# Second scan state: y completed on TensorE, decision work and projection earlier, first query ahead of the FFN down product

## The chip, the cores and the metric

The kernel runs on all 8 cores of one Trainium2 chip. Each core computes two of the sixteen batches by itself; nothing passes between the cores. The time is device microseconds of the slowest core. Lower is better.

## The reference

A batch is a 512 x 128 fp32 tensor. Two blocks follow one another, each with two residual branches on the same normalised input:

```
xn = layernorm(x)
x  = x + attention(xn) + ffn_fp4(xn)        # 8 query heads, one shared K and V; FFN of width 352 with FP4 rounding
xn = layernorm(x)
x  = x + mamba(xn) + moe(xn)                # selective scan, 16 states, 256 channels; 8 experts, top 2
```

The Mamba branch takes a layernorm of its input again, projects to xi and z (256 channels each), runs a causal convolution of four taps and a silu over xi (this is xs), and projects xs to delta, B and C. For each of the 16 states n it computes `h[t] = exp(delta[t] * A[n]) * h[t-1] + delta[t] * B[n, t] * xs[t]`, and sums `y = sum over n of C[n, t] * h[t] + D * xs`. Then `y * silu(z)` goes through the output projection. The MoE branch decides per token on two experts and weights the expert outputs `W3 (silu(W1 x) * (W2 x))`.

## The kernel before, in words

A batch lies with its 512 tokens as four tiles of 128, or, after a transposition, with channels on partitions and 512 tokens as columns. The 256 inner channels are two halves of 128 x 512. A PSUM bank holds one 128 x 512 fp32 result. `LG` are banks 0 and 1, `pair` is banks 3 and 4 (`YA` and `H1` are its halves), `YB` is bank 5, `H2` bank 6, `TP` banks 2 and 7.

The order of the work is written out by hand as lists of pieces, which every engine walks in the same order, doing only its own part of each piece; semaphores join the engines. There are three lists. `one_a` is the attention and FFN of the first batch. `both` is the attention and FFN of the second batch, with the Mamba and MoE branches of the first batch between its steps. `one_b` is the rest of the first batch and then Mamba and MoE of the second ("last") batch. Before the result of a piece is used, the engine waits; while it waits, nothing behind it on that engine starts.

In `one_a` a step `s` of the attention takes one tile of one query: `a1(s)` makes the logits on TensorE and the exponentials on ScalarE, `a2(s)` the row maximum on VectorE, the transposes of an earlier tile and, seven steps later, the product with the values (PV). The FFN's down product (L1177) stands at step `DOWN_AT`. The second batch's normalisation stands behind the steps `NORM_AFTER`; its last piece is the turn of the normalised input (`a_turn_x`), which leaves `xnT_hi` (ScalarE, L785) and `xnT_lo` (VectorE, L1588). Behind the last step stand `a_epi1` (L1642, the copy of the attention's sum), `a_query` (the first query of the second batch: three fp32r products on TensorE, a high part on ScalarE, a low part on VectorE), `a_epi2` (transposes, and the residual L1649) and `x1_stats`.

`one_b` has two parts. The tuple `TAIL` orders the passage: the last states of the first batch (`s1_n`, `s2_n`: decays on ScalarE; on VectorE the addition to y, the scan L1821, the product with B L1828, the product with C L1832), and the last batch's way up to its scan. Of this way, `g_copy`, `g_first`, `g_second`, `gexp` and `weights` decide on the experts (VectorE, with one tanh on ScalarE, L867, between `g_second` and `weights`); `xi`, `xpad`, `taps_1` to `taps_3`, `conv_tanh` and `xs` are the convolution; `xp` (L1261) projects xs to B and C, `bc` (L890) copies them to SBUF, from where SyncE writes 32 rows to DRAM and reads each back to all 128 partitions; `dt`, `soft` and `delta` make delta and u = delta * xs. Between them stand the expert pieces: `w1` a W1 product with its silu on ScalarE, `w2` a W2 product, `mg` the gate product on VectorE, `w3` a W3 product; `xa` scales the tokens for one expert (ScalarE) and turns them (TensorE), `xb` copies the turned tile to `xw_tail`.

Then follow 16 rounds `k`, with `s1`, `s2`, `w3`, `w2`, `mg` and `xw` (an `xa` or an `xb`) in the order `STATE`. In the last batch the additions to y are products with the identity on TensorE (`y_halves`, L1382), which begin with the skip `D * xs` (`b_skip`, L953 and L1371); the decay is written to the banks of `pair` (L911), whose column 0 must be zero (L1751); the products with B of states 1 to 15 are GpSimd's. `END` orders what is left: the last half states, the last tile of the last two W3 products (`b_last_tile`, L1340), the expert sum (L1859), the gate (L1848), the output product and the store.

In the first batch the additions to y are VectorE's (half 0) and GpSimd's (half 1) for states 0 to 12, and VectorE's alone (L1798, both halves) for 13 to 15. `gate_y` (L1854) multiplies y by silu(z), `b_out` (L1404) is its output product, `b_epi2` copies it, `b_epi3` turns it and adds the residual (L1840).

## Time and profile before

| | us |
|---|---|
| time, two runs | 414.8 and 417.46, median 416.13 |
| profiled execution | 414.5 |
| its span on the slowest core (core 3) | 412.5 |
| spans of the eight cores | 406.9 to 412.5 |

| engine | busy us | share |
|---|---|---|
| TensorE (PE) | 348.0 | 84% |
| VectorE (DVE) | 318.2 | 77% |
| ScalarE (ACT) | 229.1 | 56% |
| GpSimd (POOL) | 142.8 | 35% |

The profile is of one execution, on its slowest core. Times are counted from the span's start. A busy share is a mean over stages with different limits. The three lists of the kernel are stages: `one_a` up to about 120 us, `both` up to about 270, `one_b` behind it.

### The profile page before, as it was taken

What the parts mean: (1) busy time and instruction counts of PE and PEld (TensorE: products, weight loads), DVE (VectorE), ACT (ScalarE), POOL (GpSimd) and SP (SyncE); (2) the same over time, 40 slices, a digit from 0 to 9 for tenths busy, and PEclk for the clock granted to TensorE, in tenths of its full rate; (3) what the DMA queues carried; (4) which work ended last, traced back from release to release, by engine and by line L of the source; (5) the groups of instructions that cost most, each with busy time, mean ns of one, the idle gap of its engine ahead of it and who ended that gap; (6) DMA issues with size and microseconds to landing.
All of it is one profiled execution on the core that took longest, in us unless ns stands there. A gap on an engine that the chain in (4) does not pass through costs nothing.

```text
span 412.5 us, 3874 instructions; the slowest of 8 cores (406.9 to 412.5 us)
## 1 busy us (share of the span) xinstructions
PE 348.0 (84%) x1197; PEld 193.2 (47%) x1197; DVE 318.2 (77%) x507; ACT 229.1 (56%) x441; POOL 142.8 (35%) x99
## 2 busy tenths in 40 slices
PE   2788899997988969898797998838995767999987
PEld 2455566655646544554554553314431223443435
DVE  2498355876147685598798899999869949999996
ACT  0566776775636765967667685261572563445330
POOL 2037132479302014136212123132201008888860
PEclk9898999998999998999899999957996888999999
DMA  7910000000000001901213122721101087546400
GB/s 198 315 40 3 7 19 2 0 0 2 0 0 3 0 0 33 205 0 51 76 46 84 52 76 57 121 77 52 51 0 51 2 159 174 155 122 134 102 0 27
DMA packets 13492, 25.76 MB, mean 62 GB/s; under 512 B 1688, under 2 KB 3032, under 8 KB 13088
## 3 DMA queue, kind: packets, MB, share of 16 engines
q1 hardware_dynamic: 12416, 24.85, 24.0%
q10 hardware_dynamic: 1056, 0.67, 0.6%
q8 instruction: 10, 0.16, 0.2%
q14 instruction: 10, 0.08, 0.1%
HBM read 24.84 MB, written 0.67 MB: 62 GB/s over the span
## 4 chain that ended last, share of the span: by engine, by line
PE 38%; DVE 31%; ACT 9%; issue 8%; DMA 7%; POOL 4%; ACTq 1%; DVEq 0%; SPq 0%
DVE hst L1821 11%; PE bank L1184 7%; PE bank L1279 5%; PE bank L1107 3%; DVE hst L1832 3%; DMA hb<-in_w_down 3%; DVE m_g L1763 3%; DVE neg_max L1622 2%; PE bank L1099 2%; PE bank L1382 2%; PE bank L1100 2%; PE bank L1101 2%; DMA Pb<-rows 2%; PE bank L1325 2%; ACT Pb L828 2%
## 5 line engine op out<-in xcount | busy, mean ns | idle before, releaser
L1184 PE MATMUL bank<-PT,VO 128*128 128x512 f32 x128 | 66.7, 611 | 2.7 <-ACT PT L780 2.7
L1622 DVE TENSOR_REDUCE neg_max<-bank 128x1 f32<-128x512 f32 x64 | 43.7, 684 | 24.3 <-PE bank L1101 23.7
L828 ACT ACTIVATE Pb<-bank,neg_max 128x512 f32<-128x512 f32 x64 | 44.4, 694 | 17.3 <-DVE neg_max L1622 17.2
L1099 PE MATMUL bank<-xnT_hi,GT_hi 128*128 128x512 f32 x64 | 42.9, 670 | 9.2 <-ACT Pb L828 8.2
L675 POOL TENSOR_TENSOR xs<-xs,hst 128x512 f32<-128x512 f32 x13 | 16.5, 1270 | 95.9 <-DVE hst L1832 95.9
L1107 PE MATMUL bank<-ident,Pb 128*128 128x128 f32 x256 | 39.9, 280 | 8.3 <-DVE GT_lo L1588 4.3
L662 POOL TENSOR_TENSOR Pb<-Pb,rsum 128x512 f32<-128x512 f32 x20 | 23.9, 1193 | 59.1 <-DVE rsum L1627 59.1
L1107 PEld LDWEIGHTS bank<-ident,Pb 128*128 128x128 f32 x256 | 32.0, 144 | 25.1 <-issue 15.9
L780 ACT ACTIVATE PT<-bank 128x512 f32<-128x512 f32 x64 | 38.2, 597 | 3.7 <-PE bank L1107 3.5
L1382 PE MATMUL bank<-hst,ident 128*128 128x512 f32 x64 | 32.4, 626 | 4.8 <-DVE hst L1832 4.5
L911 ACT ACTIVATE bank<-delta,A_c 128x1022 f32<-128x1022 f32 x16 | 17.9, 1118 | 32.4 <-DVE hst L1821 32.4
L1821 DVE TENSOR_TENSOR_SCAN hst<-bank,dBx 128x1024 f32<-128x1024 f32 x15 | 34.2, 2282 | 0.1
L685 POOL TENSOR_TENSOR dBx<-u,BCs 128x1024 f32<-128x1024 f32 x9 | 30.6, 3396 | 5.9 <-DVE hst L1821 5.9
L837 ACT ACTIVATE Pb<-Pb,rsum 128x512 f32<-128x512 f32 x44 | 32.1, 729 | 0.0
L1832 DVE TENSOR_TENSOR hst<-hst,BCs 128x1024 f32<-128x1024 f32 x25 | 30.5, 1219 | 0.3
L685 POOL TENSOR_TENSOR dBx<-u,Pb 128x1024 f32<-128x1024 f32 x6 | 19.3, 3224 | 31.1 <-DVE dBx L1828 27.8
L1821 DVE TENSOR_TENSOR_SCAN hst<-dA,dBx 128x1024 f32<-128x1024 f32 x12 | 30.1, 2505 | 0.0
L1100 PE MATMUL bank<-xnT_lo,GT_hi 128*128 128x512 f32 x64 | 25.9, 404 | 0.0
L1101 PE MATMUL bank<-xnT_hi,GT_lo 128*128 128x512 f32 x64 | 25.7, 402 | 0.0
L1099 PEld LDWEIGHTS bank<-xnT_hi,GT_hi 128*128 128x128 f32 x64 | 12.6, 197 | 25.6 <-issue 15.9
L1184 PEld LDWEIGHTS bank<-PT,VO 128*128 128x128 f32 x128 | 20.4, 195 | 7.7 <-issue 7.1
L1325 PE MATMUL bank<-m_g,W3T 128*128 128x512 f32 x36 | 20.3, 648 | 3.6 <-DVE m_g L1763 3.6
(269 smaller groups left out, 712.8 us busy)
## 6 DMA issues: line engine op xcount, KB each, us to landing
BCs<-rows SPq DMA_DIRECT2D x25, 512.0 KB, 4.9
Pb<-rows SPq DMA_DIRECT2D x7, 512.0 KB, 5.2
wB<-rows SPq DMA_DIRECT2D x8, 256.0 KB, 3.3
W1T<-in_W SPq DMA_DIRECT2D x1, 1024.0 KB, 8.9
W2T<-in_W SPq DMA_DIRECT2D x1, 1024.0 KB, 12.3
W3T<-in_W SPq DMA_DIRECT2D x1, 1024.0 KB, 14.5
VO<-in_attn_q SPq DMA_DIRECT2D x1, 576.0 KB, 6.4
VO<-in_attn_o SPq DMA_DIRECT2D x1, 576.0 KB, 7.6
```

The source lines that it names most:

```text
L685: pool.tensor_tensor(dBx[:, k % 2], u[:], bc_of(k, b)[:, 0:1, :].broadcast_to([P, NHALF, S]), ALU.mult).then_inc(dBx_ready.sem, 1)
L780: act.activation(dst, part(tp_bank(use, a)), ACT.Copy).then_inc(tp_sem(use, a), 1)
L828: act.activation(Pb[:, p % 4, :], lg_bank(f"s{p}", a)[:], ACT.Exp, bias=neg_max[:, p % 4:p % 4 + 1], accum_out=psum_row[:, p % 4:p % 4 + 1 ...
L1099: pe.matmul(q, lhs_hi, rhs_hi, start=True, stop=False)
L1100: pe.matmul(q, lhs_hi, rhs_lo, start=False, stop=False)
L1101: return pe.matmul(q, lhs_lo, rhs_hi, start=False, stop=True)
L1107: ins = pe.transpose(q[:, t * P:(t + 1) * P], src(t), ident[:])
L1184: ins = pe.matmul(YA[:], VO[:, m, h * P:(h + 1) * P], PT[:, h % 2, m, :], start=(h == 0 and m == 0), stop=(h == NH - 1 and m == NT - 1))
L1382: pe.matmul(Y_tail[m][:], ident[:], hst[:, k % 2, m, :], start=False, stop=(k == NS - 1)).then_inc(summed, 1)
L1622: dve.tensor_reduce(neg_max[:, s % 4:s % 4 + 1], lg_bank(f"s{s}", a)[:], AX.X, ALU.max, negate=True).then_inc(max_ready.sem, 1)
L1821: dve.tensor_tensor_scan(flat(hst[:, k % 2]), flat(dA_of(k, b)), flat(dBx[:, k % 2]), 0.0, ALU.mult, ALU.add).then_inc(scan_done.sem, 1)
L1832: dve.tensor_tensor(hst[:, k % 2], hst[:, k % 2], bc_of(k, b)[:, 1:2, :].broadcast_to([P, NHALF, S]), ALU.mult).then_inc(hC_ready.sem, 1)
```

## The change

Five edits, in the order of the diff.

- `one_a`: `a_query` of the second batch moves from behind the last step to step 36, and the FFN down product from step 34 to 37. TensorE has the turn of the second batch's input at step 35, then one PV product, the query, the down product and two PV products.
- The rounds of `one_b`: the last batch's first two W2 products (`w2` 4 and 5) go from rounds 0 and 1 into `TAIL`. The skip goes from behind `w2` of round 1 to behind `s1` of round 2 (ScalarE: behind the second decay). `b_epi3` stands right behind `s2` of round 1, ahead of that round's gate product. `xa` 2 to 7 and `xb` 2 to 7 come a round later; the turn of expert 1 uses `YA` instead of a bank of `LG`.
- `TAIL`: `g_second` and `gexp` go ahead of the third `mg` and of `w1` units 8 to 11. The third `w3` goes ahead of those. `xa0` and `xb0` stand two `w1` units earlier; `xp` and `bc` go ahead of `xa1`.
- `PE_ADDS = 14`: the additions to the first batch's y of states 14 and 15 go from VectorE to TensorE. `y_completes` writes xs (which holds y so far) to `pair` by the identity, then adds the two states. The gate reads `pair`. Column 0 of `pair` is set to zero behind the gate, not behind `delta`.
- `END`: the last tile's four products stand between the two halves of the last state on TensorE, and the expert sum between the two halves of the gate on VectorE.

```diff
-DOWN_AT = 34
-NORM_AFTER = (21, 22, 28, 29, 30, 31, 35)
+DOWN_AT = 37
+NORM_AFTER = (21, 22, 28, 29, 30, 31, 35, 36)
...
-UNITS_FROM = {"w2": 0, "mg": 1, "w3": 2}
-OUT_AT = {"b_epi3": 1}
+UNITS_FROM = {"w2": 2, "mg": 1, "w3": 2}
...
-SKIP_AFTER = ("w2", 1)
+SKIP_AFTER = ("s1", 2)
...
-END = (("s1", 16), "mg", ("s2", 16), ("b_experts", 0), "w3", "w3", ("s2", 17), ("b_last_tile", 0), ("b_gate", 0),
+END = (("s1", 16), "mg", ("s2", 16), ("b_experts", 0), "w3", "w3", ("s2", 17), ("b_gate", 0),
...
+PE_ADDS = 14
...
-        "z", "w3", "w2", "mg", "w3", "w2", "w1", "w1", "g_copy", "g_first", "taps_1", "w1", "w1", "mg", "w3", "ztanh", "w1", "w1",
-        "g_second", "gexp", "taps_2", "w1", "w1", "taps_3", "conv_tanh", "weights", "s2_13", "w1", "w1", "mg", "w3", "w1", "w1",
-        "xa0", "sz", "w1", "w1", "xb0", "xa1", "soft_set", "xs", "xp", "xb1", "dt", "bc", "soft", "s2_14", "s2_15", "s2_16",
-        "s2_17", "delta", "u", "b_epi1", "b_out")
+        "z", "w3", "w2", "mg", "w3", "w2", "g_copy", "g_first", "w1", "w1", "taps_1", "g_second", "gexp", "mg", "w3", "w1", "w1",
+        "ztanh", "taps_2", "w1", "w1", "taps_3", "conv_tanh", "weights", "s2_13", "w1", "w1", "mg", "w3", "w1", "w1", "xa0", "sz",
+        "xb0", "w1", "w1", "xs", "xp", "bc", "xa1", "dt", "w1", "w1", "xb1", "soft_set", "soft", "s2_14", "s2_15", "w2", "w2",
+        "s2_16", "s2_17", "delta", "u", "b_epi1", "b_out")
...
-            one_a += [(w, 1) for w, at in zip((*NORM, "a_turn_x"), NORM_AFTER) if at == s]
-        one_a += [("a_epi1", 0), ("a_query", 1), ("a_epi2", 0), ("x1_stats", 0), ("x1_norm", 0)]
+            one_a += [(w, 1) for w, at in zip((*NORM, "a_turn_x", "a_query"), NORM_AFTER) if at == s]
+        one_a += [("a_epi1", 0), ("a_epi2", 0), ("x1_stats", 0), ("x1_norm", 0)]
...
+                    one_b += [("b_epi3", "before")] * ((part, k) == ("s2", 1))
                 elif part == "xw":
-                    one_b += [(("xb", "xa")[k % 2], (k + 1) // 2 + 1)] * (k > 0 and (k + 1) // 2 + 1 < NE)
+                    one_b += [(("xa", "xb")[k % 2], k // 2 + 1)] * (k > 1 and k // 2 + 1 < NE)
...
+            def y_completes(k, b):
+                if k == PE_ADDS:
+                    pe.wait_ge(y_summed.sem, y_summed.now(b, PE_ADDS))
+                    pe.wait_ge(xw_copied, 2)
+                    pe.wait_ge(h1_free.sem, h1_free.now(LAST, h1_at(LAST, "xp")))
+                    for m in range(NHALF):
+                        pe.matmul(pair[:, m, :], ident[:], xs_of(b)[:, m, :], start=True, stop=False)
+                pe.wait_ge(hC_ready.sem, hC_ready.now(b, k + 1))
+                for m in range(NHALF):
+                    ins = pe.matmul(pair[:, m, :], ident[:], hst[:, k % 2, m, :], start=False, stop=(k == NS - 1))
+                ins.then_inc(y_completed, 1)
...
                     if k == NS - 1 and m:
+                        b_last_tile(b)
                         pe.wait_ge(hC_ready.sem, hC_ready.now(b, k + 1))
...
-                if n >= 2 and b < LAST:
+                if 2 <= n < PE_ADDS + 2 and b < LAST:
...
             def gate_y(b):
-                dve.wait_ge(y_added.sem, y_added.now(b, POOL_ADDS))
-                dve.wait_ge(y_summed.sem, y_summed.now(b, NS))
-                dve.tensor_tensor(flat(yz_of(b)), flat(xs_of(b)), flat(sz_of(b)), ALU.mult).then_inc(yz_ready.sem, 1)
+                dve.wait_ge(y_completed, NS - PE_ADDS)
+                dve.tensor_tensor(flat(yz_of(b)), flat(pair), flat(sz_of(b)), ALU.mult).then_inc(yz_ready.sem, 1)
+                dve.wait_ge(yz_ready.sem, yz_ready.now(b, 1))
+                dve.memset(pair[:, :, 0:1], 0.0).then_inc(decay_zeroed, 1)
```

## Rows read from the trace of the kernel before

**Rows 1.** Spans of the cores, with mean granted TensorE clock.

```profile
core 2: 406.9 us, clock 0.950
core 3: 412.5 us, clock 0.942
```

**Rows 2.** Chain of waits, 320 to 343 us: start, length, what.

```profile
324.86 3.52 PE bank L1261 x4
...
328.47 0.59 ACT bc_rows L890
329.08 1.64 DMA rows<-bc_rows
330.73 8.53 DMA Pb<-rows
...
340.68 2.30 DVE hst L1821
```

**Rows 3.** Timeline of VectorE, 300 to 356 us: start, length, line, tiles, [idle before].

```profile
305.67 0.17 DVE L1728 TENSOR_SCALAR gs<-gs 128x4 f32<-128x4 f32 x1 [3.81 <-ACT gs L867]
...
314.36 0.68 DVE L1795 TENSOR_TENSOR xs<-xs,hst 128x512 f32<-128x512 f32 x1
...
329.96 1.22 DVE L1798 TENSOR_TENSOR xs<-xs,hst 128x1024 f32<-128x1024 f32 x1
...
331.13 1.36 DVE L1745 TENSOR_TENSOR u<-delta,PT 128x512 f32<-128x512 f32 x2
...
332.61 1.22 DVE L1854 TENSOR_TENSOR xs<-xs,sz 128x1024 f32<-128x1024 f32 x1
...
344.74 0.68 DVE L1840 TENSOR_TENSOR wB<-bank,x 128x512 f32<-128x512 f32 x1
...
345.34 2.28 DVE L1821 TENSOR_TENSOR_SCAN hst<-bank,dBx 128x1024 f32<-128x1024 f32 x1
...
353.45 2.28 DVE L1821 TENSOR_TENSOR_SCAN hst<-bank,dBx 128x1024 f32<-128x1024 f32 x1
```

**Rows 4.** Timeline of ScalarE, 300 to 340 us.

```profile
300.56 0.60 ACT L931 ACTIVATE hb<-bank 128x512 f32<-128x512 f32 x1 [0.26 <-PE bank L1279]
...
307.25 1.05 ACT L877 ACTIVATE dA<-PT 128x1024 f32<-128x1024 f32 x1
...
318.18 1.26 ACT L941 ACTIVATE m_s<-xn,gl 128x128 f32<-128x128 f32 x4
...
325.47 0.60 ACT L947 ACTIVATE VO<-bank 128x512 f32<-128x512 f32 x1
...
337.11 1.32 ACT L953 ACTIVATE PT<-PT,cols_c 128x512 f32<-128x512 f32 x2
```

**Rows 5.** Timeline of TensorE, 328 to 331 us.

```profile
328.30 1.98 PE L1255 MATMUL bank<-PT,dtT 128*128 128x512 f32 x4
```

**Rows 6.** Busy time by stretch: length, PE, PEld, DVE, ACT, POOL, clock, DMA, GB/s.

```profile
267.10:270.40 3.30, 0.00 (x0) 0.00 (x0) 3.30 (x4) 3.30 (x4) 0.00 (x0) 0.96 0.02 6
270.40:280.60 10.20, 6.29 (x11) 3.08 (x12) 9.54 (x22) 4.79 (x5) 3.51 (x3) 0.51 0.29 78
...
324.80:328.30 3.50, 3.50 (x6) 0.52 (x5) 3.47 (x3) 1.25 (x2) 0.00 (x0) 0.52 0.00 0
```

**Rows 7.** The page's costliest groups, the last batch's decays.

```profile
L911 ACT ACTIVATE bank<-delta,A_c 128x1022 f32<-128x1022 f32 x16 | 17.9, 1118 | 32.4 <-DVE hst L1821 32.4
```

**Rows 8.** Chain of waits, 114 to 119 us.

```profile
114.84 0.44 PE bank L1107 x4
...
117.85 0.23 PE bank L1099
```

**Rows 9.** Timeline, 115 to 121 us.

```profile
115.94 0.69 DVE L1588 TENSOR_TENSOR xnT_lo<-bank,xnT_hi 128x512 fp32r<-128x512 f32 x1 [7.73 <-ACT xnT_hi L785]
...
119.82 0.68 DVE L1649 TENSOR_TENSOR x<-bank,xres 128x512 f32<-128x512 f32 x1
```

**Rows 10.** Chain of waits, 401 to 412 us.

```profile
407.70 0.45 PE bank L1340 x4
```

More of the change, by code:

```diff
@@ L193, in program @@
                 one_b += [("b_skip", 0)] * ((part, k) == SKIP_AFTER)
-            one_b += [("b_epi3", "before")] * (OUT_AT["b_epi3"] == k)
         for p in END:
@@ L400, in program @@
         experts_turned, experts_added, out_product = plain("experts_turned"), plain("experts_added"), plain("out_product")
+        y_completed = plain("y_completed")
         gates_full, gates_copied = plain("gates_full"), plain("gates_copied")
@@ L946, in xb @@
                 act.wait_ge(xw_turned, e + 1)
-                act.activation(xw_tail[:, e, :], (LG[0] if e else YA)[:], ACT.Copy).then_inc(xw_copied, 1)
+                act.activation(xw_tail[:, e, :], (LG[0] if e > 1 else YA)[:], ACT.Copy).then_inc(xw_copied, 1)
             def b_skip(b):
@@ L1350, in xa @@
                 pe.wait_ge(xw_scaled, e + 1)
-                if e == 1:
+                if e == 2:
                     pe.wait_ge(t1_free[0], (MOVED + NU) // 2)
@@ L1354, in xa @@
                     pe.wait_ge(xw_copied, e)
-                bank = LG[0] if e else YA
+                bank = LG[0] if e > 1 else YA
                 for t in range(NT):
@@ L1428, in walk @@
                         late_w2(n)
+                    elif kind == "s2_before" and PE_ADDS < n <= NS:
+                        y_completes(n - 1, b - 1)
                     elif kind == "w3":
@@ L1747, in b_pro @@
                     dve.wait_ge(u_ready.sem, u_ready.now(b, NHALF))
-                    if b == LAST:
-                        dve.wait_ge(h1_free.sem, h1_free.now(b, h1_at(b, "xp")))
-                        dve.wait_ge(xw_copied, 1)
-                        dve.memset(pair[:, :, 0:1], 0.0).then_inc(decay_zeroed, 1)
-                    else:
+                    if b < LAST:
                         for m in range(NHALF):
@@ L1844, in b_gate @@
             def b_gate(b):
-                b_experts(b)
                 for m, summed in enumerate((y0_summed, y1_summed)):
+                    if m:
+                        b_experts(b)
                     dve.wait_ge(summed, NS)
```

## The prediction

> **What bounds the kernel now.** I read the cores first [rows 1]: all eight run one program, their spans differ by 5.6 us, and core 3, the slowest, is the one profiled. Next the chain of waits over the passage from the first batch to the second one's scans. The last batch's B and C projection (L1261) ends late, ScalarE copies it out, its rows go to DRAM and come back to all partitions, and the first scan starts at 340.68 [rows 2]. Then each engine's timeline over that stretch. VectorE has a stop of 3.81 us ahead of L1728, waiting for one small tanh, then works to 332.61 + 1.22 = 333.83, and waits until 339.26 for the transfer [rows 2, 3]. ScalarE has that tanh behind four more expert evictions [rows 4]. TensorE has the projection behind the turn of expert 1, which waits for ScalarE's scaling. At full clock four records of 512 columns take 1.98 us with their start [rows 5], 0.43 each when they follow one another, so 0.86 per 128x512 product; the projection took 3.52 [rows 2]. The granted clock by stretch says why [rows 6]: it ran at half, 1.2 GHz. In the same rows TensorE ran 10.2 us at half after 3.3 us without a matmul.
>
> From the second scan, at 345.34, the change leaves every state's scan, product with C and gate product on VectorE, and they set the pace. So the gain is read at that scan, plus the two ends.
>
> **The tail's order.** Decision part two goes ahead of the third gate product, and the tanh ahead of expert units 8 to 11. The tanh can then follow the eviction that ends at 300.56 + 0.60 = 301.16, so L1728 starts at about 301.4 instead of 305.67: 4.27 earlier. Behind it VectorE has no idle time up to L1795 at 314.36 [rows 3], which becomes 310.1. Two covers: VectorE was done with the taps at 301.86 (305.67 less 3.81) with the second decision and the third gate among them, and still has the same work; so 301.4 may be 301.9, 0.5 lost at most. ScalarE's convolution tanh ended at 308.30 [rows 4] and is now two evictions earlier; VectorE asks for it at 309.
> VectorE's rest of the first batch ran from 314.36 to 329.96; without one addition of 1.22 (below) it ends at 324.5.
> On TensorE the third unit's W3 product can now start at 307.95, two expert products follow (310.7), their evictions (311.3), ScalarE's scaling of 1.26 (312.5), four transposes (0.44), two expert products (314.7), then the projection, 1.98: 316.6. ScalarE's copy ends at 317.2 instead of 329.06. With 1.64 and even the long 8.53 of [rows 2] the rows are there at 327.4, ahead of the gate (332.1, below): the transfer leaves the path. SP issues the same transfers in the same order.
> Expert 1's turn comes next: scaling (318.5), turn and delta product (321.0), two expert products (322.6), eviction and copy to xw_tail, 0.60 each: 323.8. The product with delta ended 6.4 us behind that copy (326.07 to 332.49, [rows 3, 4]); at the same distance it ends at 330.2, still hidden, and less stands between the two now.
>
> **TensorE's additions.** Removed: two VectorE additions of 1.22 [rows 3]. Added on TensorE: xs and states 14 and 15 by the identity, six products; and two W2 products of the last batch move ahead of state 15's. The first of them waits for the second copy to xw_tail (323.8); eight products of 0.86 and 0.16 of drain give 330.85. This is the wait that replaces the transfer. Then comes the gate, 1024 columns, now read from PSUM. No row has that form: L1840 reads a bank and took 0.68, L1795 reads SBUF alone and took 0.68 [rows 3], so I take L1854's 1.22: 332.1.
> The Trainium skill (VectorE: DVE Perf Modes, The TRN2 errata) counts 62 cycles more per VectorE instruction for a PSUM source than for SBUF; by it the gate, and the sum, would be 0.06 us worse. The two rows show no such difference.
> The memset now stands behind the gate, so ScalarE's first decay (1.12, [rows 7]) starts at 332.2, beside VectorE's first product with B. From the landed rows to the scan that product took 1.42 [rows 2]: first scan 333.5. Nothing else is queued on VectorE behind the waiting gate. The second scan came 4.66 after the first, with a gate product and the first batch's residual (0.68 each) between; both are still there: 338.2 against 345.34. **Term: -7.1.** With all eight products at half clock it is 6.9 less, -0.2; with nothing behind the product of delta left to wait for, -7.8.
>
> **The skip's place.** It moves behind the second decay on ScalarE. TensorE gets the skip's two products no longer before the first scan but 4.1 us after its start (scan 2.30, decay 1.12, half of 1.32). Then come state 0's two, W3 with its identity, one W2, a turn and state 1's two: 4.1 + 1.7 + 1.7 + 1.7 + 0.9 + 0.4 + 1.7 = 12.2. The fourth scan, 12.77 after the first (353.45, [rows 3]), waits for the last of these. At full clock 0.5 is to spare. But between the first batch's output product and the skip TensorE has only one turn, which is the kind of pause that [rows 6] show ahead of half speed; one spell of 3.5 us, as in its third row, costs 1.7, of which 1.2 reaches the scan. **Term: +0.9** (0 to 2.3, the spell over all six first products). The expert turns one state later cost nothing: W2 of expert 2 is read first at state 4, a state behind its copy; without that cover, one copy, 0.6.
>
> **The front.** The first query of the second attention goes ahead of the FFN down product and two PV products. The same TensorE work stands there, but the query needs xnT_hi and xnT_lo. The turn started 0.16 before 114.84 [rows 8] and xnT_lo ended at 116.63 [rows 9]: 1.95 later. Between lie only the turn (0.44) and one PV product (0.86), so TensorE idles 0.65, with the down product queued behind. The last PV ends later by that and by the query (0.71, three records like the one at 117.85): 1.36. From there the copy and the transposes need 1.45 to L1649, where it was 1.93 because the query's low part stood on VectorE in between. Net 0.9; statistics, norm and the first maximum hang on L1649 in VectorE's order. **Term: +0.9** (0.2 without the idle time, 1.4 if nothing is won back).
>
> **The end.** The last tile's four records (0.45, [rows 10]) move into the wait for the last half state, whose product then starts 0.15 later. **-0.3** (0 to -0.5).
>
> **Sum.** -7.1 + 0.9 + 0.9 - 0.3, and 0.6 for a spell of half clock (1.7) in one of three cases around the y products: -5.0. The profiled execution took 414.5 (span 412.5 and 2.0 around it): 409.5. Both runs shown (414.8 and 417.46, median 416.13) lie above it, so I take **409.8**.
>
> **Rivals.**
> *Faster.* No spell of half clock, and a front that costs 0.2: -7.1 + 0.2 - 0.3, so 407.3. For it: in my order TensorE pauses no longer than 1.9 us before the gate. Against: the slowest of eight cores sets the time. Chance 0.22.
> *Little left.* One spell in the y products (+1.7), one at the skip (+1.2), front 1.4: -3.1, so 411.4, and up to 414 with one more spell or two. Chance 0.17.
> *Slower.* TensorE falls to 1.2 GHz by the delta product and stays there until the fourth scan: y +6.9, skip +2.3, front +0.9, end -0.3: -7.1 + 9.8, so 417.2. It decides once about 13 us are at half; the longest in [rows 6] is 10.2, behind 3.3 us with no matmul at all. That the additions make this stretch denser speaks against it. Chance 0.06.
> The Trainium skill has a rule on its side (TensorE: Matmul & The Clock Gate, What's actually happening): throttled is the default state and activity releases it. By that rule, with which [rows 6] agree, each pause in the order puts its successors at risk.
> *Not what it says.* The order moves core 3, but another core sets the time. Core 2 ended 5.6 us earlier [rows 1], so a gain of 5.0 fits above even a core that gains nothing; no case of its own.
>
> The forecast, 408 to 411, has 0.55. The range, 405.5 to 414.3, takes in the faster case, with 1.8 us below it (a third of the spread of the cores, which is drawn anew), and the one with little left. A measurement tells about 2% from no change, here below 407.8 or above 424.5: faster 0.20, nearly all of it the faster rival; same 0.78; slower 0.02, the tail of the slower one.
>
> **What would show it.** The tanh of L867 near 301; the copy of B and C near 317, with its rows landed before the gate; VectorE idle ahead of the gate with TensorE's y as releaser; the first scan near 333.5 plus the front's shift, the fourth 12.8 to 14 after it; L1649 0.9 later; the last tile ahead of the last state product. I am wrong if the gate waits for delta or a transfer, if y runs at half throughout, or if a state in the loop takes longer than before.

## The result, and the profile after

| | before | after |
|---|---|---|
| time, median of the runs | 416.15 (11 runs, 414.80 to 417.46) | 412.81 (12 runs, 411.27 to 415.48) |
| ratio of after to before, 95% interval | | 0.9922 [0.9901, 0.9943] |
| profiled execution, its slowest core | core 3, 412.5 [rows 1] | core 0, 411.2 |

The change makes the kernel 0.8% faster, 2.4 to 4.1 us. The forecast was 409.8, 1.5% faster: right in sign and inside its range (405.5 to 414.3), but outside the band that it held likeliest (408 to 411), and it promised nearly twice the gain. All ratios here compare executions in which all cores ran undisturbed; in some executions of any of these kernels the cores of one die or more have a lower granted clock and take some per cent longer.

Most line numbers of the changed kernel are 3 higher on TensorE and ScalarE (16 or 17 behind the new function) and 15 to 19 higher on VectorE: the scan is L1836 (before L1821), the decision's L1728 is L1747, the gate product L1854 is L1869, the residual add L1649 is L1668, the B and C projection L1261 is L1264. The cores first, the slowest and the fastest:

```profile
core 0: 411.2 us, clock 0.947
...
core 6: 407.0 us, clock 0.962
```

VectorE on the slowest core, core 0, which answers to [rows 3]: start, length, line, tiles, and in brackets the idle time before and what ended it.

```profile
303.48 0.17 DVE L1747 TENSOR_SCALAR gs<-gs 128x4 f32<-128x4 f32 x1 [1.39 <-ACT gs L870]
...
330.13 1.36 DVE L1764 TENSOR_TENSOR u<-delta,PT 128x512 f32<-128x512 f32 x2 [3.66 <-ACT delta L886]
335.32 1.23 DVE L1869 TENSOR_TENSOR xs<-bank,sz 128x1024 f32<-128x1024 f32 x1 [3.83 <-PE bank L1378]
...
336.66 1.22 DVE L1843 TENSOR_TENSOR dBx<-u,Pb 128x1024 f32<-128x1024 f32 x1
337.99 2.29 DVE L1836 TENSOR_TENSOR_SCAN hst<-bank,dBx 128x1024 f32<-128x1024 f32 x1
...
342.65 2.28 DVE L1836 TENSOR_TENSOR_SCAN hst<-bank,dBx 128x1024 f32<-128x1024 f32 x1
...
347.72 2.29 DVE L1836 TENSOR_TENSOR_SCAN hst<-bank,dBx 128x1024 f32<-128x1024 f32 x1 [0.93 <-PE bank L1399]
...
352.45 2.29 DVE L1836 TENSOR_TENSOR_SCAN hst<-bank,dBx 128x1024 f32<-128x1024 f32 x1 [0.58 <-PE bank L1399]
```

The transfer of B and C has left this stretch: the product with B (L1843) follows the gate at once, where VectorE had waited 5.4 us for the rows. In its place stand the two waits in front: 3.66 us for delta and 3.83 us for TensorE's y (L1378). And the third and fourth scan now wait for TensorE's y products in the state loop (L1399), which they did not before. The chain of waits of the same core says why these are late: start, length, what.

```profile
321.76 3.00 PE bank L1258 x4
324.76 2.13 PE bank L1282 x4
326.89 1.22 issue
328.11 1.95 PE bank L1375 x4
330.06 1.72 PE bank L1378 x4
331.78 1.72 PE bank L1317 x4
333.50 1.73 PE bank L1378 x4
...
342.22 3.46 PE bank L1387 x4
345.68 1.91 PE bank L1399 x4
```

L1258 is the delta product, for the most part at half clock on this core (3.00; on six of the eight 1.72). Then come two expert products, a pause, xs, state 14, two W2 products (L1317) and state 15, all in one queue. The pause ends with ScalarE's second copy to `xw_tail`, for which the xs product has to wait:

```profile
327.42 0.59 ACT L950 ACTIVATE VO<-bank 128x512 f32<-128x512 f32 x1
```

L1387 is the skip: 3.46 us for four records that take 1.7 at full clock; the granted clock over it is 0.55.

As one profile shows one execution, I read the passage as distances on VectorE on all eight cores, from the timelines. Means of the eight cores, us:

| distance | before | after | difference |
|---|---|---|---|
| first attention: last maximum to residual add | 14.01 | 15.13 | +1.1 |
| second attention: last maximum to the copy of the result | 16.17 | 17.36 | +1.2 |
| residual add to the decision's weights (L1728, now L1747) | 35.9 | 30.7 | -5.2 |
| weights to the end of xs | 8.8 | 8.8 | 0 |
| end of xs to first scan | 24.7 | 24.3 | -0.4 |
| first to second scan | 5.7 | 4.7 | -1.0 |
| second to fourth scan | 8.1 | 10.1 | +1.9 |
| half state to the last addition of the output | 6.68 | 6.39 | -0.3 |

The attention rows, and the last, agree on the cores to 0.02 us in each kernel; the tail's vary by what clock a core was granted (end of xs to first scan: 20.5 to 26.9 before, 23.7 to 25.7 after). The sum is -2.7, near the -3.3 of the times. The mean spans of the two profiles differ by 1.5 only: the stretches that are left out, in which no edit stands, were 1.3 longer in the changed kernel's profile, and in either kernel they differ by more than that from core to core. (The profiled execution of the kernel before, 414.5, was also 1.65 below its median.)

### The profile page after: what moved, and what is told of

Its sections match the earlier page's. It is cut to its first block, busy times and chain, and to the rows that moved or that the text cites. A ratio compares the mean times of both kernels' runs of the same rounds, so it can differ in the third digit from the quotient of the medians.

```text
span 411.2 us, 3894 instructions; the slowest of 8 cores (407.0 to 411.2 us)
## 1 busy us (share of the span) xinstructions
PE 351.5 (85%) x1209; PEld 195.4 (48%) x1209; DVE 316.5 (77%) x505; ACT 228.9 (56%) x441; POOL 142.9 (35%) x99
## 4 chain that ended last, share of the span: by engine, by line
PE 44%; DVE 27%; ACT 11%; issue 7%; DMA 5%; POOL 4%; ACTq 1%; DVEq 0%; SPq 0%
DVE hst L1836 10%; PE bank L1187 7%; PE bank L1282 5%; PE bank L1110 4%; DMA hb<-in_w_down 3%; PE bank L1399 3%; DVE m_g L1778 3%; DVE hst L1847 2%; PE bank L1317 2%; PE bank L1102 2%; DVE neg_max L1641 2%; ACT Pb L831 2%; PE bank L1104 2%; PE bank L1103 2%; PE bank L1328 2%
## 5 line engine op out<-in xcount | busy, mean ns | idle before, releaser
L1187 PE MATMUL bank<-PT,VO 128*128 128x512 f32 x128 | 67.9, 618 | 3.7 <-ACT PT L783 3.7
L783 ACT ACTIVATE PT<-bank 128x512 f32<-128x512 f32 x64 | 38.2, 597 | 3.6 <-PE bank L1110 3.5
L1836 DVE TENSOR_TENSOR_SCAN hst<-bank,dBx 128x1024 f32<-128x1024 f32 x15 | 34.3, 2283 | 1.6 <-PE bank L1399 1.5
L1399 PE MATMUL bank<-hst,ident 128*128 128x512 f32 x64 | 31.4, 610 | 1.8 <-DVE hst L1847 1.8
L840 ACT ACTIVATE Pb<-Pb,rsum 128x512 f32<-128x512 f32 x44 | 32.1, 729 | 0.0
L1847 DVE TENSOR_TENSOR hst<-hst,BCs 128x1024 f32<-128x1024 f32 x25 | 30.5, 1219 | 0.3
L688 POOL TENSOR_TENSOR dBx<-u,Pb 128x1024 f32<-128x1024 f32 x6 | 19.3, 3222 | 31.2 <-DVE dBx L1843 27.3
L1836 DVE TENSOR_TENSOR_SCAN hst<-dA,dBx 128x1024 f32<-128x1024 f32 x12 | 30.1, 2504 | 0.0
L1103 PE MATMUL bank<-xnT_lo,GT_hi 128*128 128x512 f32 x64 | 25.3, 396 | 0.0
L1187 PEld LDWEIGHTS bank<-PT,VO 128*128 128x128 f32 x128 | 20.5, 198 | 8.0 <-issue 5.2
L922 ACT ACTIVATE m_th<-bank 128x512 f32<-128x512 f32 x12 | 7.2, 597 | 27.6 <-PE bank L1282 27.6
```

Of the source, the lines that this page charges most:

```text
L688: pool.tensor_tensor(dBx[:, k % 2], u[:], bc_of(k, b)[:, 0:1, :].broadcast_to([P, NHALF, S]), ALU.mult).then_inc(dBx_ready.sem, 1)
L783: act.activation(dst, part(tp_bank(use, a)), ACT.Copy).then_inc(tp_sem(use, a), 1)
L1103: pe.matmul(q, lhs_hi, rhs_lo, start=False, stop=False)
L1187: ins = pe.matmul(YA[:], VO[:, m, h * P:(h + 1) * P], PT[:, h % 2, m, :], start=(h == 0 and m == 0), stop=(h == NH - 1 and m == NT - 1))
L1399: pe.matmul(Y_tail[m][:], ident[:], hst[:, k % 2, m, :], start=False, stop=(k == NS - 1)).then_inc(summed, 1)
L1836: dve.tensor_tensor_scan(flat(hst[:, k % 2]), flat(dA_of(k, b)), flat(dBx[:, k % 2]), 0.0, ALU.mult, ALU.add).then_inc(scan_done.sem, 1)
```

## The experiments

**Three undos, and all of them together.** The theory: the tail's order is a gain that three other parts of the change partly spend. Each undo puts one part back as it was.

The front:

```
-DOWN_AT = 37
+DOWN_AT = 34
-NORM_AFTER = (21, 22, 28, 29, 30, 31, 35, 36)
+NORM_AFTER = (21, 22, 28, 29, 30, 31, 35)
...
-one_a += [("a_epi1", 0), ("a_epi2", 0), ...
+one_a += [("a_epi1", 0), ("a_query", 1), ("a_epi2", 0), ...
```

> The changed kernel with the front alone put back: the first query of the second attention behind the last PV product, the FFN down product at step 34 in both attentions. Theory: the new front costs 0.9 us ahead of the first batch's residual (TensorE waits for the low part of the turned input) and, since the step number of the down product holds for both attentions, 1.2 us at the end of the second one, where the copy of the attention's sum came 17.36 us after the last row maximum instead of 16.17 on all eight cores. Both vanish: about 2.1 us below the changed kernel, some 410.7, 0.987 of the kernel before; copy 16.17 after the last maximum. Rival: the second attention's end is bound by VectorE's queue and the 1.2 us came from the transfers, which landed later in that profile: then the distance stays near 17.4 and the time falls by 0.9 at most.

Measured: 14.01 and 16.17 us on the two attention distances, on all cores but one, which shows 17.87 in the second (two of its products behind a pause of 1.99 us took 1.84 and 1.91, 1.02 on core 0). Two comparable executions took 408.83 and 410.13 us, against 413.88 to 416.12 for the kernel before; there is no ratio. The front cost something, and twice: in the first attention as forecast, and in the second, which the forecast had left out. In the first, TensorE waits for the query's low part with the down product queued behind (the changed kernel, core 0):

```profile
110.95 0.50 PE L1102 MATMUL bank<-xnT_hi,Wqk_hi 128*128 128x512 f32 x1 [0.55 <-DVE xnT_lo L1607]
```

The second has another reason. There `DOWN_AT` moves the down product as well, but no query comes ahead of it. TensorE's timeline of the second attention in the changed kernel:

```profile
256.45 1.98 PE L1187 MATMUL bank<-PT,VO 128*128 128x512 f32 x4 [0.91 <-ACT PT L783]
...
260.85 2.74 PE L1180 MATMUL bank<-hqT,wdT 128*128 128x512 f32 x6
263.42 1.88 PE L1187 MATMUL bank<-PT,VO 128*128 128x512 f32 x4
```

and with the front undone:

```profile
254.15 2.74 PE L1180 MATMUL bank<-hqT,wdT 128*128 128x512 f32 x6
256.73 2.74 PE L1187 MATMUL bank<-PT,VO 128*128 128x512 f32 x6
```

The down product (L1180) used to stand where TensorE waits for the last transposed probabilities. Moved to a later step, it leaves 0.91 us of idle time ahead of the PV products (L1187) and takes its own time behind them.

The skip:

```
-SKIP_AFTER = ("s1", 2)
+SKIP_AFTER = ("w2", 1)
```

> The changed kernel with the skip put back ahead of the second decay (behind round 1). Theory: the skip's two products on TensorE, 4.1 us after the first scan's start and after a pause that halves the clock, hold state 0's and state 1's y and with them the third and fourth scan. Put back, the second to third scan takes 4.06 us instead of 4.9 to 6.3, the third to fourth 4.06 instead of 4.73: 1.6 to 2.9 us less, about 410.8, 0.987 of before. Rival: the later expert turns or the two early W2 products crowd TensorE there; then the two distances stay above 4.5 and the time falls by less than 0.8 us.

Measured: ratio 0.9874 [0.9801, 0.9947]; 4.66, 4.06 and 4.06 us between the first four scans. The skip's place is worth 1.9 us, and all of it lies in the third and fourth scan. TensorE with the skip back, core 2:

```profile
331.97 1.98 PE L1421 MATMUL bank<-xs,owT 128*128 128x512 f32 x4 [1.39 <-DVE xs L1869]
334.64 0.66 PE L1428 MATMUL bank<-ident,xqT 128*128 128x128 f32 x4 [0.69 <-ACT xqT L961]
335.34 1.96 PE L1387 MATMUL bank<-PT,ident 128*128 128x512 f32 x4
```

The skip (L1387) directly follows the transposes and takes 1.96 us; behind the pause of 2.29 us that the changed kernel has there it took 3.46 on core 0, and 2.75 to 3.75 on the eight cores.

TensorE's additions:

```
-PE_ADDS = 14
+PE_ADDS = 16
 def gate_y(b):
-    dve.wait_ge(y_completed, NS - PE_ADDS)
-    dve.tensor_tensor(flat(yz_of(b)), flat(pair), flat(sz_of(b)), ...
+    dve.wait_ge(y_added.sem, y_added.now(b, POOL_ADDS))
+    dve.wait_ge(y_summed.sem, y_summed.now(b, NS))
+    dve.tensor_tensor(flat(yz_of(b)), flat(xs_of(b)), flat(sz_of(b)), ...
```

(and the memset of the bank behind u again, where it was).

> The changed kernel with the additions of states 14 and 15 back on VectorE, the gate reading SBUF and the zeroed column ahead of the gate; the new order is kept. Theory: with the new order the transfer and delta are early, so TensorE's y is now the last thing that the first scan waits for, and VectorE's own additions would end sooner. From the end of xs to the end of the gate 18.5 us instead of 22.3 to 24.3 (VectorE's queue 16.8, delta's product ends at 17.2 on undisturbed cores, gate 1.2), the first scan 19.8 after xs instead of 23.7: about 4 us below the changed kernel, 408.8, 0.982 of before. Rival: the rows of B and C or delta end last there, and the first scan comes at 22 or later after xs: then the gain is under 2 us. Second rival, the one in the diff's favour: VectorE's two additions of 1.22 us push the gate later than TensorE does, and the time rises by 1 to 2.4 us.

Measured: ratio 0.9866 [0.9790, 0.9941]. The gate ends 19.29 us after xs on five cores and the first scan follows at 20.53, where the changed kernel has 22.28 and 23.72, also on five; on the other three, whose delta product ran in part at half clock (2.7 to 2.9 us for 1.9), it is 20.3 and 21.5. So VectorE's own additions end 3 us sooner than TensorE's. VectorE waits for delta in the changed kernel, 1.65 us on most cores, and the additions fill that wait: its product with delta ends 17.95 us after xs, only 0.72 later than without them. But the first two scans then stand 5.20 us apart in the mean and the next two distances are 5.45 and 4.73: some of the gain is given back, and by the ratios it is 2.3 us of the forecast 4.

All three:

> The changed kernel with front, skip and additions all put back: what is left of the change is the order of the passage, the later expert turns and the end. Theory: the three costs add up, since they lie one behind the other on the path: 2.1, 1.9 and 4.0 us below the changed kernel, about 404.8, 0.973 of the kernel before. If they hide one another, it stays above 407 (0.978).

Measured: ratio 0.9785 [0.9712, 0.9858], 1.4% below the changed kernel's own. The tail's order (with the later expert turns and the early W2 products, which belong to it) and the end, the only parts left, carry more than the whole gain; the other three parts are losses. The ratio is about what the forecast gave for costs that partly hide one another (0.978), but its interval takes in the 0.973 of costs that add up. Yet from the first to the fourth scan there are 14.2 us where the skip undone alone had 12.8. TensorE's timeline on core 2 shows it:

```profile
330.66 3.78 PE L1421 MATMUL bank<-xs,owT 128*128 128x512 f32 x4 [5.01 <-DVE xs L1874]
335.13 1.12 PE L1428 MATMUL bank<-ident,xqT 128*128 128x128 f32 x4 [0.69 <-ACT xqT L961]
336.04 3.26 PE L1387 MATMUL bank<-PT,ident 128*128 128x512 f32 x4
```

Without products of its own TensorE stood idle for 5.01 us ahead of the out product (L1421), and that and the skip ran at half clock: 3.78 us for 1.98 (granted clock 0.50), 3.26 for 1.96. So TensorE's additions may have a use nobody asked of them, which the runs below try: they keep the clock up.

**The down product in each attention by itself.**

```
-DOWN_AT = 37
+DOWN_AT = (36, 34)
-if s == DOWN_AT:
+if s == DOWN_AT[a]:
```

> The changed kernel with one edit: the FFN down product's first half stands behind step 36 in the first attention and behind step 34 in the second; the second attention's first query stays where the change put it. Theory (two costs were laid on the attentions: the down product after the query, which leaves TensorE idle for 0.65 us and puts the last PV products later, and the same down product moved in the second attention, where no query pays for it): last maximum to residual add 14.2 to 14.5 us in the first attention (15.13 in the changed kernel, 14.01 in the one before), last maximum to the copy of the result 16.17 in the second (17.36), whole kernel 1.7 to 2.0 us below the changed kernel. Rival 1 (the query ahead of the last PV products is the cost of the front, wherever the down product stands): first attention stays at 15.0 to 15.2, second falls to 16.17, whole kernel 1.2 below. Rival 2 (the second attention's 1.19 us have nothing to do with the down product): second attention stays at 17.36.

Measured: ratio 0.9900 [0.9872, 0.9929]; first attention 14.31 us on all cores, second 16.17 on six of them and 17.87 on two. The theory holds: with the down product ahead of the query, 0.3 us is all that the query costs, and 0.8 of the 1.1 came from the down product queued behind the waiting query. Rival 1 asked for 15.0 or more, rival 2 for 17.36. The whole gained less than the distances: by the ratios it is 0.9 us below the changed kernel, where 1.7 to 2.0 were forecast, and the two intervals overlap.

**The skip ahead of the gate, with VectorE's additions.** Front and additions undone, the skip in the tail's list:

```
-        "s2_16", "s2_17", "delta", "u", "b_epi1", "b_out")
+        "s2_16", "s2_17", "delta", "u", "b_skip", "b_epi1", "b_out")
```

> The changed kernel with the front as before the change and the 14th to 16th y additions on VectorE again, as in the run that undid all three, but the skip's copy and products now stand ahead of the first out products, behind u, in place of inside the state loop; the tail's new order and the new end stay. Theory (TensorE, idle for 5 us ahead of the gate when VectorE adds, ran the out product and the skip at the low clock, and these 3.8 and 3.1 us set the distances of the first scans; ahead of the gate the skip runs in TensorE's idle time): first scan 20.5 to 21.2 us after xs, first to second scan 4.1 to 4.7 (5.64 in the run that undid all three), second to fourth 8.1 to 8.4 (8.6), whole kernel 1.0 to 2.0 below that run, about 405. Rival 1 (the skip's scaling on ScalarE, now ahead of the first decay, delays the first scan): first scan 21.8 or later, whole kernel no lower than that run. Rival 2 (the out product waits behind the skip at the low clock and only shifts): first to second scan stays at 5.4 or more.

Measured: ratio 0.9837 [0.9808, 0.9866]. The theory fell, rival 2 was right. First scan at 20.53, then 7.15 us to the second (6.2 to 7.6). TensorE's timeline on core 2:

```profile
327.34 3.75 PE L1387 MATMUL bank<-PT,ident 128*128 128x512 f32 x4 [4.52 <-ACT PT L956]
330.88 3.08 PE L1421 MATMUL bank<-xs,owT 128*128 128x512 f32 x4
334.65 0.66 PE L1428 MATMUL bank<-ident,xqT 128*128 128x128 f32 x4 [0.69 <-ACT xqT L961]
```

VectorE's, ahead of the second scan:

```profile
335.34 0.69 DVE L1859 TENSOR_TENSOR wB<-bank,x 128x512 f32<-128x512 f32 x1 [2.77 <-PE bank L1428]
```

Now the skip comes first out of the idle time and takes the low clock, the out product waits behind it, and the first batch's residual (L1859), which stands ahead of the second scan in VectorE's order, waits 2.77 us. The idle time, not the order behind it, was the cost.

**The skip ahead of the gate, with TensorE's additions.** The same edit of the list, alone, on the changed kernel.

> The changed kernel with one edit: the skip's copy and products stand ahead of the first out products, behind u and behind TensorE's y, in place of inside the state loop behind the second decay. Theory (the skip in the loop costs 1.9 us because the y product of the first state is queued behind it at the low clock; beside the gate it is hidden): first scan within 0.2 us of the changed kernel's 23.7 after xs, then 4.66, 4.06 and 4.06 between scans (4.66, 5.34, 4.73), whole kernel 1.5 to 2.0 us below the changed kernel, about 411. Rival (it only moves the wait: the first out product stands behind the skip and the residual of the tile comes later): first to second scan 5.5 or more, whole kernel no lower.

Measured: ratio 0.9894 [0.9872, 0.9916], against 0.9922 for the changed kernel, so the whole gained less than the forecast 1.5 to 2.0 us (0.28% is 1.2). The distances are as the theory has them: 4.66, 4.06 and 4.06 on every core, first scan at 23.72 on five cores and 25.4 on three, whose delta came 1.7 later. TensorE's timeline on core 0:

```profile
328.73 1.88 PE L1378 MATMUL bank<-hst,ident 128*128 128x512 f32 x4
330.44 1.88 PE L1387 MATMUL bank<-PT,ident 128*128 128x512 f32 x4
332.16 1.88 PE L1421 MATMUL bank<-xs,owT 128*128 128x512 f32 x4
```

The same edit that cost 1.5 us between the first two scans when TensorE had been idle hides the skip when it had not: three products in a row at full clock (granted clock 1.00 from 327 to 334 us). (State 0's y product, behind a pause of 1.60, then took 3.52, and the scans covered it.)

**The old order of the tail, all else as changed.** `TAIL`, `UNITS_FROM`, the places of the transposes and of the first batch's residual, as before the change. With them the first two W2 products stand in the rounds again, behind TensorE's additions, and these wait for the first copy to `xw_tail`, not the second.

> The changed kernel with the tail's order of the kernel before (the first products of the experts, the taps, the transposes of the weighted inputs, the first down products and the tile's residual where they stood); TensorE's last additions, the front, the skip's place and the end stay as changed. Theory (the tail's order is worth 5.2 us up to the weights and lands the rows of B and C before the gate; under the old order the rows land so late that TensorE's additions cost nothing): residual add to weights 35.9 us (30.7 in the changed kernel), first scan 24 to 26 us after xs and released by the rows or by the product with them, whole kernel 5 to 6.5 us above the changed kernel, 418 to 419, so slower than the kernel before. Rival 1 (part of the 5.2 us comes from TensorE's additions, not the order): residual add to weights 31 to 34. Rival 2 (TensorE's additions cost their 3 us here too): gate 22 us or more after xs and the first scan right behind it, released by the gate and 2 us or more later than in the kernel before (26.7 or more).

Measured: ratio 1.0102 [1.0062, 1.0142], so slower than the kernel before, and 1.8% above the changed kernel. The order is what makes the change a gain. The rows of B and C are back on the chain of waits (core 3):

```profile
327.09 0.59 ACT bc_rows L893
327.70 1.63 DMA rows<-bc_rows
...
329.35 10.54 DMA Pb<-rows
...
339.99 1.24 DVE dBx L1843
```

The gate ended at 19.9 us after xs in the mean, well ahead of them, so under the old order TensorE's additions cost nothing: rival 2 is out. On seven cores it is 19.45 to 19.70, hardly later than in the kernel before (19.3): the same two states on TensorE are not late by themselves, without the pause and the W2 products among them. But the distance to the weights was 34.3, not 35.9, which speaks in part for rival 1. The next run but one shows that it is not the additions.

**One state on TensorE.** From the changed kernel, one number:

```
-PE_ADDS = 14
+PE_ADDS = 15
```

> The changed kernel with one edit: only the 16th y addition on TensorE, the 15th back on VectorE. Theory (the three microseconds that the gate came later are TensorE's queue: xs, two states and two w2 parts behind each other): gate 19.2 to 19.8 us after xs and first scan 20.5 to 21.2 (22.28 and 23.72 in the changed kernel), the skip's place unchanged so that the second to fourth scan stay 4.9 to 5.4 and 4.73, whole kernel 2.5 to 3.0 us below the changed kernel, 408 to 409. Rival (the products of xs, which wait for the copy of B and C out of the bank and for the transposes, set the gate alone): gate 21 or later, whole kernel within 1.3 us of the changed one.

Measured: ratio 0.9847 [0.9811, 0.9882]. The gate ends 19.11 us after xs on five cores (20.8 on the three whose delta was late) and the first scan stands at 20.55 on four of them, as early as with VectorE's additions; then 4.66, so no half clock in the way. The theory holds and the rival, that xs alone is late, is out. In the changed kernel the queue held xs, state 14, W2, state 15 behind a pause of 1.22; here the W2 products come ahead of xs and fill it (core 6):

```profile
324.17 1.88 PE L1317 MATMUL bank<-VO,W2T 128*128 128x512 f32 x4
325.89 1.88 PE L1375 MATMUL bank<-xs,ident 128*128 128x512 f32 x4
327.61 1.88 PE L1378 MATMUL bank<-hst,ident 128*128 128x512 f32 x4
```

So the edit changes the order of the queue as well as the number of states; two states with the W2 products ahead of xs were not tried. And the transfer is close again: on core 7 the rows of B landed 0.99 us behind the gate, and the first scan stands at 21.56.

**The front alone, on the kernel before.** The reverse of the first undo, with nothing else of the change.

> The kernel before with the change's front alone: the second attention's first query ahead of the last PV products, the FFN down product's first half at step 37 in both attentions; nothing else of the change. Theory (the front is a loss by itself): last maximum to residual add 15.13 us in the first attention (14.01), last maximum to the copy 17.36 in the second (16.17), everything behind it moved by the sum, whole kernel 2.0 to 2.6 us above the kernel before, ratio 1.005 to 1.006. Rival (the later start meets slack at the tail, where the scan waited for a transfer that starts no later): the distances as above, but the first scan at the same time as before, whole kernel within 0.8 us of the kernel before.

Measured: ratio 1.0037 [1.0008, 1.0065], 0.3 to 2.7 us slower. The two distances are 15.13 and 17.36 as in the changed kernel, so the front is a loss of 2.3 us where it stands, but only about 1.5 of it arrives, and not for the rival's reason: the first scan did not stay where it was (25.3 us after xs, 24.7 before). What comes back does so in the distance to the weights, 33.8 us for 35.9. Busy time by stretch of the kernel before, core 6, from the residual add at 268.1 (length, busy time of PE, PEld, DVE, ACT, POOL, granted clock, DMA share, GB/s):

```profile
274.00:280.00 6.00, 5.19 (x11) 2.22 (x9) 6.00 (x9) 1.37 (x3) 0.63 (x1) 0.66 0.26 72
280.00:286.00 6.00, 5.64 (x18) 3.05 (x19) 5.37 (x14) 0.31 (x1) 1.66 (x2) 0.72 0.45 90
```

and of the front alone, core 6, from the residual add at 272.8:

```profile
278.70:284.70 6.00, 4.83 (x12) 2.10 (x10) 6.00 (x9) 1.68 (x3) 0.66 (x1) 0.73 0.15 54
284.70:290.70 6.00, 6.00 (x23) 3.25 (x24) 5.37 (x14) 1.37 (x2) 1.63 (x2) 1.00 0.48 90
```

Both start the tail at half clock behind an idle stretch: in the 6 us ahead of these rows TensorE is busy for 2 and the granted clock is 0.50. With the down product late, the clock is 1.00 in the second stretch here; with it early, 0.72 in the mean. Counted from the residual add, this second stretch had 1.00 on six of the eight cores of this run, on four of the run with the old order and on one of the kernel before. In the first two the cores with 1.00 took 33.4 us to the weights and those with 0.72 took 35.0 to 35.1. Under the old order the distance is 34.3 (the run with the old order) and 33.8 (this one) with the down product late, 35.9 with it early. Under the new order it is 30.1 to 30.7 either way. So the order is worth 5.4 us to the weights with the down product at 34 (35.9 to 30.5) and 3.6 with it at 37 (34.3 to 30.7). What links the product's place to the clock more than 20 us later was not tried; one profiled execution stands for each kernel, and this run moves the query as well.

**All the better parts together.** One state on TensorE, the skip ahead of the gate, the front as before the change; the tail's order and the end of the change.

> The changed kernel with three edits: only the 16th y addition on TensorE (the 15th goes back to VectorE), the skip ahead of the first out products behind TensorE's y, and the front as before the change; the tail's new order and the new end stay. Theory (the gate needs VectorE's early end, and the out product and the skip need a TensorE that has not stood idle: one state's products, which run while VectorE makes its last addition and u, give both): gate 19.2 to 19.8 us after xs (22.28 with two states on TensorE, 19.29 with none), first scan 20.5 to 21.2, then 4.66 or less, 4.06 and 4.06 between scans (7.15 for the first of them with none on TensorE and the skip at the same place), whole kernel 2.3 to 3.0 us below that run, about 405. Rival 1 (one state on TensorE still leaves an idle stretch, and the skip and the out product run at the low clock): first to second scan 6 or more, whole kernel no lower than that run. Rival 2 (TensorE's products of xs alone are what is late, not the second state): gate 21 or later after xs, whole kernel about 407.

> The kernel with one state on TensorE, the skip ahead of the first out products and the front as before the change, timed again: in its first timing every execution had the cores of at least one die at a granted clock of 0.94 or less, while the other cores ended at 399 to 403 us. Theory (that clock came from outside the kernel, as it also came over some executions of the kernel before): undisturbed executions end at 403 to 406 us, ratio to the kernel before 0.972 to 0.979, 1.5 to 2.5 us below the run with no state on TensorE. Rival (the kernel itself, whose TensorE stands idle less, draws the lower clock): again every execution has a die at 0.94 or less and the time is 410 us or more.

The distances came out as the theory of the first has them, in both, and its two rivals are out: on the cores at full clock the gate ends 19.1 us after xs, the first scan stands at 20.55, then 4.66, 4.06 and 4.06. From xs to the fourth scan that is 33.3 us, for 35.8 with no state on TensorE and the skip in the same place (the two kernels differ in TensorE's additions alone), 34.8 with the skip at its old place, and 38.2 or more in the changed kernel. TensorE's timeline on core 6 of the second run:

```profile
322.76 1.88 PE L1317 MATMUL bank<-VO,W2T 128*128 128x512 f32 x4
324.47 1.88 PE L1375 MATMUL bank<-xs,ident 128*128 128x512 f32 x4
326.19 1.88 PE L1378 MATMUL bank<-hst,ident 128*128 128x512 f32 x4
328.98 1.96 PE L1387 MATMUL bank<-PT,ident 128*128 128x512 f32 x4 [0.91 <-ACT PT L956]
330.77 1.88 PE L1421 MATMUL bank<-xs,owT 128*128 128x512 f32 x4
```

No pause in this stretch is longer than 0.91, and every product runs at full clock. But the whole kernel's time stays open, and there is no ratio: in all 15 executions of the two runs at least two cores had a granted clock of 0.94 or less and ended last, with medians of 412.65 and 415.78. Cores at 0.957 or more ended at 398.8 to 403.7 us. In the second run the kernel before had two or more such cores in 10 of 11 executions (median 426.34), which speaks for the theory; in the first it had them in only 4 of 17, and the kernel with one state alone in 2 of 6, while this kernel had them in all 8, which speaks for the rival. Whether a TensorE that stands idle less draws the lower clock itself was not settled. The fastest version with a measured ratio is the one with the three undos, 0.9785; the one-state change gives 0.9847 for one number.

## Why the prediction came out as it did

- **The tail's order and TensorE's additions, -7.1, with +0.6 for half clock: right in size, but not in its parts.** From the residual add to the second scan the means give -5.2 - 0.4 - 1.0 = -6.7, where the forecast had -6.5. It had them as -4.3 up to L1728, -2.9 from there to the first scan (35.0 on core 3, to 32.1) and nothing between the scans. The 32.1 came out, as 32.5 on five cores, but core 3 had been one of the late ones: the mean before was 33.5, and on core 6 (29.3) the transfer held nothing up. That the parts add up to the forecast is in part luck. In the mean the change traded the wait for the transfer for one as long; its gain up to the first scan lies ahead of L1728. What held: the rows landed before the gate; TensorE's y as the releaser of VectorE's idle time; the second copy to xw_tail as what TensorE's y waits for.
- **The product with delta was put 2.9 us too late, and that hid a choice.** The forecast has it end 6.4 us behind the second copy, as in the kernel before; it came 3.5 behind it, as ScalarE's load of a table (1.28) and delta (1.45) follow the copy at once. TensorE's y, by contrast, was about right: its end comes 20.7 us after xs by the forecast and 21.0 on five cores. So with nothing but the product of delta to wait for the forecast saw 0.7 us (-7.8 for -7.1), and called TensorE's y "the wait that replaces the transfer". With VectorE's own additions the gate came 3 us sooner. Under the old order the transfer ended on most cores behind either gate, VectorE's at 19.3 us after xs or TensorE's at 19.5 to 19.7; the new order took that cover away, and by its pause and its W2 products made TensorE's additions late.
- **The skip, +0.9, was the mis-sized term: 1.9.** The forecast let a spell of half clock be one possibility; it came, whole or in part, on all eight cores in the profile of the changed kernel. And I let the fourth scan alone wait. On core 0 the skip was ready 4.2 us after the first scan (4.1 forecast), took 3.46, and state 0's y followed 1.91 later: the third scan waits already (0.93), and the fourth again (0.58).
- **The front, +0.9, was right in its place and missed in its extent.** TensorE idled 0.55 (0.65 forecast), and from the copy to L1649 it was 1.44 us (1.45). The first attention lost 1.1, as the last PV ended 1.6 later, not 1.36: the query held TensorE for 0.80 behind the pause, not 0.71, and the rest was not taken apart. The missed part is the second attention: `DOWN_AT` is read there too, and its down product was moved off an idle stretch for 1.2 us more, which the sum had at nothing. I costed the edit at the one list that the query stands in and never looked for the other uses of the number.
- **The end, -0.3: right**, 0.29 on every core.
- **The sum.** The two misses are +1.0 (skip) and +1.2 (second attention), with 0.2 at the front: -5.0 becomes -2.6, which is the -2.7 of the table and within the measured 2.4 to 4.1.
- **The rivals.** What happened is close to *little left* (411.4 to 414) and for one of its reasons, the half clock at the skip with all its price; the spell in the y products did not come, and the front cost more than that rival's 1.4, for a reason it did not have. *Slower* did not come: the y products of the gate ran at full clock on all eight cores of the profile. The rule on its side was nonetheless the one to read on. The rows show TensorE at the 1.2 GHz level for the skip behind its pause of 2.29 us (3.46), and, without the additions, for the skip behind 4.52 (3.75) and the out product behind 5.01 (3.78). The Trainium skill (TensorE: Matmul & The Clock Gate, What's actually happening) has throttled as the default and activity as what releases it; by that rule TensorE's additions keep the clock up for what follows, and the runs without them agree, as their first products took about twice as long.

## What to carry to other kernels

When an addition is moved to another engine, cost its end on both engines under the order that the change makes, and redo each distance taken from the old one: 6.4 us had become 3.5, and the old order's longest wait had been a cover. Moving a constant moves every place that reads it: list its readers before costing one. And before an engine's work is taken away or a product is put behind a pause, look at what TensorE runs next: here one state's products in the gap kept what follows at full clock; none left the next two products at half, and two, with W2 products queued among them, made the gate three microseconds late.

## What the runs showed of the chip

- A gate product of 1024 columns took 1.23 us reading the bank and 1.23 reading SBUF; no difference of the two forms was seen.
- On cores 0 and 1 of the changed kernel the rows give a granted clock of 0.81 from 298 to 310 us, between the two levels; on core 0 two-record products there took 1.05 us on the chain of waits, 0.86 at full clock. Cores 0 and 1 of the kernel before have such a stretch too (0.82 and 0.83 from 296 to 308).
- In the two executions with the second attention's down product (2.6 us) at its later place and the old order of the tail, TensorE reached full clock sooner in the tail, in a stretch that begins more than 20 us behind that product, on six and on four of the eight cores (one in the kernel before), and the tail was 1.7 to 2.1 us shorter up to the weights. That the product's place is the cause was not shown.
